# Eight-core transformer layer: M by halves of Wk with Wq resident, row statistics split between VectorE and ScalarE, FFN slabs moved into Q', first output tiles slab by slab

## The edit

The order of the passes over M becomes all four quarters of Wq against the first half of Wk, then against the second. Wq has four buffers in place of two, and M is two tensors, one for each half. The row statistics of the core's own 16 tiles are a sum on VectorE, squares of the centred row by ScalarE into PSUM banks 4 to 7, and one maximum over those squares on VectorE in place of max and min; the units of M then have four banks. All 16 FFN slabs are handled in Q' (none in M). GpSimd centres the transposed rows (`xt_centre`). The first key block and Q are loaded during the FFN. The first four output tiles are made slab by slab of Wv, output values have four buffers, and the Wv loads are placed later.

```diff
-PASSES = [(0, 0), (0, 1), (1, 0), (1, 1), (2, 0), (3, 0), (2, 1), (3, 1)]
+PASSES = [(0, 0), (1, 0), (2, 0), (3, 0), (2, 1), (3, 1), (0, 1), (1, 1)]
-ITEMS += [('wk', j) for j in range(8, 16)] + [('wq', j) for j in range(4, 8)]
-ITEMS += [('nat', t) for t in range(5)] + [('wq', j) for j in range(8, 12)]
-ITEMS += [('nat', t) for t in range(5, 9)] + [('wq', j) for j in range(12, 16)]
-ITEMS += [('nat', t) for t in range(9, 16)]
+ITEMS += [('wq', j) for j in range(4, 12)] + [('nat', 0), ('nat', 1)]
+ITEMS += [('wq', j) for j in range(12, 16)] + [('nat', 2), ('nat', 3)]
+ITEMS += [('wk', 8), ('wk', 9), ('nat', 4), ('wk', 10), ('wk', 11), ('nat', 5)]
+ITEMS += [('wk', j) for j in range(12, 16)] + [('nat', t) for t in range(6, 16)]
...
-for _z in range(16):
-    ITEMS += [('fk', _z), ('xt', _z)]
-ITEMS += [('nat', 16 + k) for k in range(4)]
+ITEMS += [('xt', x) for x in range(4)]
+for _z in range(12):
+    ITEMS += [('fk', _z), ('xt', _z + 4)]
+for _z in range(4):
+    ITEMS += [('fk', 12 + _z), ('nat', 16 + _z)]
...
-WV_AFTER = [('X', 2, 2)] * 3 + [('X', 2, 5)] + [('X', 2, 6)] * 2 + [('X', 2, 7)] * 2 + \
-    [('X', 3, h) for h in (0, 0, 1, 1, 2, 2, 3, 3)]
+SQ_AT = [17, 19, 23, 25, 27, 29] + [32 + 2 * t for t in range(10)]
+WV_AFTER = [('X', 2, 2), ('X', 2, 4), ('X', 2, 5), ('X', 2, 7), ('X', 3, 0)] + \
+    [('X', 3, h) for h in (2, 2, 3, 3, 4, 4, 5, 6, 7, 7, 7)]
+WV_BUF = [2, 2, 2, 2, 2, 0, 1, 2, 0, 1, 2, 0, 1, 2, 0, 1]
+O_UNITS = [(t, k) for k in range(4) for t in range(4)] + [(i, k) for i in range(4, 16) for k in range(4)]
...
-                            b = (u - 8) % 5
-                            p.wait_ge(s_me, b + 1 if u < 13 else u - 4)
+                            b = u % 4
+                            p.wait_ge(s_me, u - 3)
...
-                        if n < 3 and k % 4 == 1:
-                            fk_transpose(4 * n + 4 + k // 4)
-                        if n < 3 and k % 4 == 3:
-                            fk_spread(4 * n + 4 + k // 4)
+                        if k % 4 == 1:
+                            fk_transpose(4 * n + k // 4)
+                        if k % 4 == 3:
+                            fk_spread(4 * n + k // 4)
...
+                def squares(t):
+                    it, k = IT_IX[('nat', t)], t % 2
+                    if t > 0:
+                        a.wait_ge(s_mm, t)
+                    else:
+                        a.wait_ge(s_me, 8)
+                    a.wait_ge(s_sum, t + 1)
+                    a.activation(psA[:, 2048:4096], RG[it % 4], AF.Square, bias=TMP[:, 2 + k:3 + k],
+                                 accum_out=TMP[:, 4 + k:5 + k]).then_inc(s_sq, 1)
+                    a.wait_ge(s_sq, t + 1)
+                    a.activation(TMP[:, 6 + k:7 + k], TMP[:, 4 + k:5 + k], AF.Sqrt, scale=1.0 / E, bias=EPS).then_inc(s_sd, 1)
+
+                def abs_max(t):
+                    k = t % 2
+                    a.wait_ge(s_mm, t + 1)
+                    a.activation(TMP[:, 8 + k:9 + k], TMP[:, 8 + k:9 + k], AF.Sqrt).then_inc(s_am, 1)
...
+                    if u - 2 in SQ_AT:
+                        abs_max(SQ_AT.index(u - 2))
+                        row_norm(SQ_AT.index(u - 2))
+                    if u in SQ_AT:
+                        squares(SQ_AT.index(u))
...
+                def row_mean(t):
+                    it, k = IT_IX[('nat', t)], t % 2
                     v.wait_ge(s_ld[it % 4], 16 * (it // 4 + 1))
-                    v.tensor_reduce(TMP[:, 8:9], RG[it % 4], axis=AX.X, op=ALU.max).then_inc(s_dv, one())
-                    v.tensor_reduce(TMP[:, 9:10], RG[it % 4], axis=AX.X, op=ALU.min).then_inc(s_dv, one())
+                    v.tensor_reduce(TMP[:, k:k + 1], RG[it % 4], axis=AX.X, op=ALU.add).then_inc(s_dv, one())
+                    wait_small()
+                    if t >= 2:
+                        v.wait_ge(s_sq, t - 1)
+                    v.tensor_scalar(TMP[:, 2 + k:3 + k], TMP[:, k:k + 1], -1.0 / E, None, op0=ALU.mult).then_inc(s_sum, 1)
+
+                def square_max(t):
+                    k = t % 2
+                    v.wait_ge(s_sq, t + 1)
+                    v.tensor_reduce(TMP[:, 8 + k:9 + k], psA[:, 2048:4096], axis=AX.X, op=ALU.max).then_inc(s_mm, 1)
...
+                for n, (kind, j) in enumerate(HEAD):
+                    if n >= 2 and HEAD[n - 2][0] == 'nat':
+                        row_scales(HEAD[n - 2][1])
+                    if kind == 'nat':
+                        row_mean(j)
+                    else:
                         weight_cast(kind, j)
...
+                    if n >= 1 and HEAD[n - 1][0] == 'nat':
+                        square_max(HEAD[n - 1][1])
...
+                def xt_centre(x):
+                    n, it = x // 4, IT_IX[('xt', x)]
+                    t = RG[it % 4].rearrange("p (c e) -> p c e", c=4)
+                    g.wait_ge(s_ld[it % 4], 16 * (it // 4 + 1))
+                    g.wait_ge(s_mub, n + 1)
+                    g.tensor_tensor(t, t, MUB.rearrange("p (o e) -> p o e", o=1).to_broadcast([128, 4, 512]),
+                                    op=ALU.subtract).then_inc(s_xm, 1)
...
+                    if ITEMS[n] == ('xo', 12):
+                        q_load(0)
+                        use_load(0)
...
-                for i in range(16):
+                for x, (i, k) in enumerate(O_UNITS):
...
```

More of the change, by code:

```diff
@@ L177, in build_nc @@
         WK = at("WK", 64, [2, 16, 1024], BF16)
[L178 to L182, removed]
+        WQ = [at(f"WQ{i}", o, [16, 512], BF16) for i, o in enumerate((128, 144, 32, 48))]
+        XC = [at("XC0", 48, [16, 512], BF16), at("XC1", 128, [16, 512], BF16)]
+        T8 = at("T8", 32, [4, 512])
+        NXS = at("NXS", 40, [4, 512], BF16)
+        NKS = at("NKS", 44, [16, 128], BF16)
         QO = at("QO", 144, [16, 512], BF16)
@@ L206, in build_nc @@
         NY4 = [at(f"NY4{i}", 136 + 2 * i, [E], I8) for i in range(3)]
[L207 to L210, removed]
+        RES = [at(f"RES{i}", 64 + 8 * i, [E]) for i in range(4)]
+        PXB = [at("PXB0", 144, [16, 512], BF16), at("PXB1", 96, [16, 512], BF16)]
+        WS = [at(f"WS{i}", o, [E]) for i, o in enumerate((112, 120, 196))]
+        V = [at(f"V{i}", o, [E]) for i, o in enumerate((184, 160, 168, 176))]
         off = [204 * KB]
@@ L357, in _ @@
                         if i == 0:
-                            for z in range(4 * k, 4 * k + 4):
+                            for z in range(4 * k, min(4 * k + 4, 11)):
                                 p.wait_ge(s_nkl[z], 16)
+                            if k >= 2:
+                                p.wait_ge(s_nk, 4 * k + 4)
                             p.wait_ge(s_qe, 64)
@@ L450, in _ @@
                 p.wait_ge(s_te, P_BASE[4])
-                for i in range(16):
+                for x, (i, k) in enumerate(O_UNITS):
                     g, t = i // 4, i % 4
-                    if t == 0:
+                    if x % 16 == 0:
                         p.wait_ge(s_pxl[g % 2], 16 * (g // 2 + 1))
[L455 to L465, removed]
+                    if g == 0 and t == 0:
+                        p.wait_ge(s_wvc, 4 * k + 4)
+                    if x < 8:
+                        p.wait_ge(s_pe, 64)
+                    else:
+                        p.wait_ge(s_v, x - 7)
+                    for c in range(16):
+                        j = p.matmul(bank(x % 8), PXB[g % 2][:, c, 128 * t:128 * t + 128],
+                                     WV[:, k, c, :], start=(c == 0), stop=(c == 15))
+                    j.then_inc(s_o, 1)
@@ L531, in _ @@
                     m_evict(u)
[L532 to L541, removed]
+                    if u - 2 in SQ_AT:
[3 more added lines that the diff above has]
+                        squares(SQ_AT.index(u))
+                    if u == 55:
+                        a.wait_ge(s_xst[0], 128)
+                        a.wait_ge(s_bc, 1)
+                        a.activation(MUB, bank(5), AF.Copy).then_inc(s_mub, 1)
+                    if u >= 57 and u % 2 == 1:
+                        xc_cast((u - 57) // 2)
                 for n in range(4):
@@ L544, in _ @@
                         u = 16 * n + k
+                        if k == 0 and n < 3:
+                            a.wait_ge(s_bc, n + 2)
+                            a.activation(MUB, bank(5), AF.Copy).then_inc(s_mub, 1)
                         a.wait_ge(s_q, u + 1)
@@ L551, in _ @@
                             a.dma_start(out=q_d[n][:, k - 3:k + 1, :], in_=QO[:, k - 3:k + 1, :]).then_inc(s_qst[k // 4], 16)
-                        if k % 4 == 1 and (n < 3 or k == 1):
-                            nk_round(4 * n + 3 + k // 4)
+                        if k % 4 == 1 and u > 1:
+                            nk_round(u // 4 - 1)
                         if k % 4 == 1 and n < 3:
@@ L628, in _ @@
                         a.dma_start(out=pxT_d[g][:, u, :], in_=PXS[x % 4]).then_inc(s_pst[x % 4], 16)
[L630 to L636, removed]
```

(117 more changed lines are left out.)

176 lines of the change are left out of this document (72 added, 104 removed).

## What the kernel has to compute

```python
xn = layernorm(x)                      # x: (4, 4096, 2048) f32
K, Q, V = xn @ Wk.T, xn @ Wq.T, xn @ Wv.T
p = softmax(causal(Q @ K.T / sqrt(2048)))
attn = round(p @ V * 1e4) / 1e4
xq = fake_quant(xn, 8 bits, per row)
kq = fake_quant(kernel, 8 bits, per column)
ffn = fake_quant(relu(xq @ kq + fake_quant(bias)), 8 bits, per row)
out = x + attn + ffn
```

## The kernel as it stood

| | |
|---|---|
| median of three runs | 1672.46 us |
| the profiled execution, its span | 1665.3 us, 1663.6 us |
| TensorE busy | 1439.9 us, 87% |
| VectorE, ScalarE, GpSimd busy | 761.6, 578.4, 124.9 us |

### One profiled run, no edit

The page is one execution under the profiler, slowest core; times in us unless marked ns, Lnnn a source line. Parts: engine busy times, 40 slices in busy tenths (PEclk is TensorE's granted clock), DMA queues, the critical chain, the costliest instruction groups (busy, mean ns, idle before and its releaser), DMA issues.

```text
span 1663.6 us, 18932 instructions; the slowest of 8 cores (1634.8 to 1663.6 us)
## 1 busy us (share of the span) xinstructions
PE 1439.9 (87%) x6945; PEld 673.5 (40%) x6945; DVE 761.6 (46%) x979; ACT 578.4 (35%) x647; POOL 124.9 (8%) x93
## 2 busy tenths in 40 slices
PE   5499457588998996989997888999999996999997
PEld 2144223234444442444443353454455443444443
DVE  2314556767868710578758342422443110133332
ACT  0117557544544554565522030040023100233333
POOL 0000000010101100523541000000000000000000
PEclk9799779799999998999998899999999997999999
DMA  9933765458667699797874856477478996356751
GB/s 259 315 136 114 215 210 157 127 188 280 240 218 275 208 297 314 234 270 245 301 240 149 282 145 236 154 258 246 170 234 282 314 319 249 120 171 222 224 169 76
DMA packets 98955, 368.49 MB, mean 222 GB/s; under 512 B 7824, under 2 KB 49072, under 8 KB 73136
## 3 DMA queue, kind: packets, MB, share of 16 engines
q1 hardware_dynamic: 42224, 295.91, 56.2%
q10 hardware_dynamic: 47152, 37.77, 6.8%
q0 software_dynamic: 9488, 33.59, 5.3%
HBM read 279.18 MB, written 88.10 MB: 221 GB/s over the span
## 4 chain that ended last, share of the span: by engine, by line
PE 44%; DMA 25%; ACT 12%; DVE 11%; issue 6%; ACTq 1%; SPq 0%; DVEq 0%; POOL 0%; POOLq 0%
PE pspool L414 13%; PE pspool L463 13%; PE pspool L433 8%; DMA xn_d<-XN 5%; DMA WS<-wv 4%; PE pspool L343 4%; PE pspool L320 4%; ACT XN L482 3%; DMA ny_d<-NYS 3%; ACT XN L478 3%; DMA RG<-wk 3%; DVE U L838 3%; DMA RG<-fker 3%; ACT XN L489 2%; DVE TMP L840 2%
## 5 line engine op out<-in xcount | busy, mean ns | idle before, releaser
L320 PE MATMUL pspool<-WK,WQ 128*128 128x512 bf16 x896 | 213.0, 400 | 73.8 <-DVE WQ L666 41.6
L343 PE MATMUL pspool<-XC,Mt 128*128 128x512 bf16 x1024 | 234.4, 390 | 5.1 <-ACT QO L548 5.1
L366 PE MATMUL pspool<-NK,NXB 128*128 128x512 bf16 x1024 | 224.8, 382 | 12.5 <-ACT QO L548 10.4
L463 PE MATMUL pspool<-WV,PXB 128*128 128x512 bf16 x1024 | 221.2, 379 | 0.0
L414 PE MATMUL pspool<-KR,QBe 128*128 128x512 bf16 (+1 forms) x928 | 195.6, 375 | 16.2 <-DVE SRall L895 9.2
L320 PEld LDWEIGHTS pspool<-WK,WQ 128*128 128x128 bf16 x896 | 89.9, 102 | 194.0 <-issue 101.4
L433 PE MATMUL pspool<-PTb,XR 128*128 128x512 bf16 (+3 forms) x768 | 151.1, 357 | 17.3 <-DMA XR<-xn_d 17.2
L366 PEld LDWEIGHTS pspool<-NK,NXB 128*128 128x128 bf16 x1024 | 100.8, 99 | 134.9 <-issue 17.1
L343 PEld LDWEIGHTS pspool<-XC,Mt 128*128 128x128 bf16 x1024 | 102.0, 100 | 127.7 <-issue 18.2
L463 PEld LDWEIGHTS pspool<-WV,PXB 128*128 128x128 bf16 x1024 | 100.2, 98 | 120.8
L414 PEld LDWEIGHTS pspool<-KR,QBe 128*128 128x128 bf16 x928 | 92.2, 99 | 119.3 <-issue 21.5
(11 more groups left out here) (112 smaller groups left out, 1350.3 us busy)
## 6 DMA issues: line engine op xcount, KB each, us to landing
KR<-xcT_d SPq DMA_DIRECT2D x20, 2048.0 KB, 11.0
RG<-wq SPq DMA_DIRECT2D x16, 1024.0 KB, 7.9
RG<-wk SPq DMA_DIRECT2D x16, 1024.0 KB, 13.0
RG<-xo SPq DMA_DIRECT2D x16, 1024.0 KB, 11.6
xn_d<-XN ACTq DMA_DIRECT2D x32, 512.0 KB, 8.5
RG<-fker SPq DMA_DIRECT2D x16, 1024.0 KB, 6.0
RG<-xoT SPq DMA_DIRECT2D x16, 1024.0 KB, 9.2
RG<-xe SPq DMA_DIRECT2D x16, 1024.0 KB, 9.2
```

The source lines that it names most:

```text
L320: i = p.matmul(bank(b), WQ[a % 2][:, c, 128 * t:128 * t + 128], WK[:, h, c, 512 * n:512 * n + 512], start=(c == 0), stop=(c == 15))
L343: i = p.matmul(bank(b), Mt[:, k, c, :], XC[n % 2][:, c, :], start=(c == 0), stop=(c == 15))
L366: j = p.matmul(bank((x + 6) % 7), NXB[n % 2][:, c, 128 * t:128 * t + 128], NK[:, 4 * k:4 * k + 4, c, :], start=(c == 0), stop=(c == 15))
L463: j = p.matmul(bank(4 * (i % 2) + k), PXB[g % 2][:, c, 128 * t:128 * t + 128], WV[:, k, c, :], start=(c == 0), stop=(c == 15))
```

## Forecast, written ahead of the run

The prediction took TensorE, idling on waits for weights in M, to set the time. Its terms, minus 83, plus 8, minus 8, minus 9 and minus 14, sum to minus 106 us from 1672: 1566 us, range 1530 to 1606.

## Measured

Slower: a run takes 0.53% more time than it did.

The kernel after takes 1679.28 us (median) against 1668.94 us for the kernel before, timed on the same chip; the ratio is 1.0053, 95% interval 1.0028 to 1.0079. Some executions of every kernel fall in a slower state of the chip, and they are left out of each ratio here, though not of the medians. Profiled, the slowest core spans 1674.6 us against 1663.6 us. The chain row of the page names the load of transposed pieces and the store of FFN slabs (`nk_d<-NKS`), neither of which was among the large shares of before.

The account below looks back on a forecast made before the run.

Parts of the forecast that it names:

- Q' keeps its pace of one FFN slab per four units: In Q', one FFN slab per four units as before; only the transpose's waits grow, plus 8 us.
- the transpose's 25.2 us of waits: TensorE's waits for the transpose over ten slabs before, said to grow with the slabs moved in: plus 8 us.
- The strongest way to a slower end: Statistics at 14 us per tile and GpSimd's centring starving Q' at each slab, 60 and 50 us more; no gain left, 1685 us.
- M was to end near 292 us: The product of Wk and Wq, ending at 374.86 us before, was to gain 83 us, mostly in its second four passes.
- The cycle of the statistics: In M, the two-engine loop of norm, square, maximum and small operations: about 9 us per row tile against 6.9 for its units.
- near 150 us, as they do before: In M, the end of passes one to four, claimed to be the same as in the kernel before.
- All of Wq resident by about 95 us: In M, the time by which the whole of Wq is loaded at the rates of the table.
- 8 to 12: In M, the us that the last Wk piece waits for row tile 5; with the statistics loop some 30 us.
- The FFN: minus 8 forecast: The FFN stage starts sooner, which was to save 8 us.
- Scores and P x: minus 23 forecast in two terms: Minus 9 us from the early first key block, minus 14 from slab-by-slab output and spread Wv loads before X.
- The wait for a key block: In the scores, loading the first key block early was to take most of a 12.8 us wait: minus 9 us.
- The 17.2 us before P x: The wait before X, most of it to go through slab-by-slab output and spread Wv loads: minus 14 us.

## Afterwards

### Why the prediction was wrong

The main cause: in the kernel after, the stage of Q' takes 357.8 us against 278.0 before, and this eats the 69 us gained elsewhere. The first eleven of the FFN slabs handled there go round a loop of 20 us or more, while TensorE has 14.6 us of work for each. The largest part of it is an order on GpSimd: the store of a finished slab is issued after the centring of the next transposed piece. The next slab's rounding waits for that store, the ring of loads waits for that rounding, and the piece to be centred is loaded only after the rounding before. With this store moved ahead of the centring, nothing else changed, Q' fell by 32.5 us and the ratio to the kernel before from 1.0053 to 0.989. With nothing but this hold put into the kernel before, it became slower by 3.46% and its Q' longer by 61.5 us. Both took or gave the link itself: ScalarE's waits for that store in Q' were 0.8 us before, 65.2 us after, 49.9 us with the hold put into the kernel before, and none with the store first.

- "Q' keeps its pace of one FFN slab per four units", plus 8 us: this is the step that failed, by 72 us. It took the transpose's 25.2 us of waits as a small tax on each slab that would be paid a few more times. They were the sign that the slabs' own loop, 17.4 us apart in the kernel before, was already longer than TensorE's 14.6 us. The change moved all 16 slabs behind M and lengthened that loop to 22.4 us. Had the pace stayed, four more slabs in Q' at 17.4 instead of 14.6 us would have cost about 11 us (an estimate from these figures), near the forecast; it is the pace that did not stay. On TensorE the loss is some 68 us of waits for the transpose (19.4 to 87.4 us in Q') and 18 us of dearer matmuls, less about 10 us of waits for evictions, inside Q' and at its end, that went.

- What else the runs tell of the 80 us: the store's place 32.5; the place of four small row scales on VectorE, behind a maximum that waits for a load, 9.6 (6 in the mean over the cores); the centring on GpSimd, with the copied mean row and the order of the stores that goes with it, 9.6 more (11 in the mean). These shares hold in the order in which the three were undone, one on top of the other; the same hold in the kernel before cost 61.5 us. The last 28 us stay when all three are undone: slabs 18.8 us apart, none ready before Q' begins, and the last four beside row tiles. About 11 us of them are the four more slabs of the estimate above; no run splits the rest.

- The strongest way to a slower end was named as a slow loop of statistics, 14 us per tile, worth 60 us, together with GpSimd's centring, "4.5 us a piece", starving Q' for 50 us. Its 1685 us is close to the measured time by luck: the first half did not happen (9.1 us per tile), and the second was half right. 1685 us is also under 1% above the time before, so by the stated chances it had 0.03, and its own terms give 1566 + 110 = 1676 us. With half of each centring left out, Q' fell by 18.5 us of the 80. The instruction took 4538 ns against 2274 ns for the same subtraction on VectorE in the kernel before. The Trainium skill (GPSIMD Engine Reference, section 3.1, Elementwise — side-by-side cycle accounting) has 4497 against 2293 ns for a `tensor_tensor` addition of 2048 f32; the trace agrees. The cost was less the instruction than what stood behind it in the same program.

- M was to end near 292 us and ended at 337: minus 38 us instead of minus 83. Besides the shorter wait for Wq (41.6 to 15.7 us), some 25 us of the gain are waits for slabs that left M with them: 18.9 us for the first slab's maximum and 5.8 us for transposes. The cycle of the statistics was right, 9.1 us per tile measured for about 9 forecast. The failed term is the weights. The first four passes were to end "near 150 us, as they do before", but they end at 162 us in the kernel before too: the trace was misread by 12 us. "All of Wq resident by about 95 us" ignored that row tiles 0 and 1 stand in the ring ahead of its last quarter and are let go only by their norms, at units 19 and 21, so the fourth pass began at 132 us and ended near 162 us. The second half of Wk, between row tiles, cost 31.3 us of waits, not 8 to 12. With all weights ahead of the row tiles M ended at 317.8 us; the rest is the statistics, which then held TensorE in other places.

- The FFN: minus 8 forecast, minus 6.2 measured. Of it 5.4 us is a wait for the spreading of the other half's means (5.8 to 0.4 us). The wait for the last eviction ahead of the FFN, 10.4 to 5.1 us, is counted in Q' here.

- Scores and P x: minus 23 forecast in two terms, minus 24.6 measured on the slowest cores, 19 in the mean over the eight. The split was off. The wait for a key block fell only from 12.8 to 10.1 us: in neither kernel was it a wait for the first block. TensorE waited at the first block of the second group of scores (5.8 us before, 5.3 after) and at the first of the third group (7.0 and 4.8), and the early load of the first block takes neither away. The 17.2 us before P x went altogether, and the matmuls cost 4.7 us less.

The ranges were far too narrow for a change that rewires which engine releases which: 0.95 for a gain rested on adding up terms, and no loop through the ring was followed to its end in the new order.

### What to carry to other kernels

Where an engine both computes and issues stores, put each store in its program before any work that waits for something which the store itself lets go. Follow the ring: who frees the slot, and what must that engine do first? Before moving a chain of work under another stage, take its period from the trace (here 17.4 us) and compare it with the work it is to hide under (14.6 us). Small regular waits can be that period showing, as the 25.2 us in ten pieces were here. And a wait that is removed on paper is worth the distance to the next limit, here the next pieces of the same load ring.

### What the runs showed of the hardware that wasn't expected

TensorE's granted clock fell with the gaps of the loop: in Q' it averaged 0.87 of the higher of its two levels (1.2 and 2.4 GHz) after the change against 0.96 before, and the same 1024 matmuls had 252.4 us of busy time against 234.4 us. With the store moved first it averaged 0.91 and they had 240.3 us. So the matmuls between the short waits of this loop became dearer too; part of the longer Q' is busy time, not idle time.

The store of a slab of 512 KB from GpSimd had a median of 3.1 to 4.4 us from issue to landing in the four kernels that hold it behind a centring, and of 10.6 to 11.0 us in the four that issue it as soon as the slab is rounded, the kernel before among them. In the kernel after, single ones took 3.9 to 16.8 us. Yet ScalarE waited 43 to 65 us in Q' for the short, held stores and at most 8 us for the long ones: what counts is when the store is issued and not how long it takes. Why it takes longer when issued at once, no run shows.
